# Layers: the attention rounds taken two at a time

## The diff under test

Nothing is computed otherwise. On TensorE rounds go in twos: the transposes of two rounds, then the scores of two rounds, then (in early rounds) `outputs` of the group before, then the values of two rounds. A transpose comes now four rounds behind its scores. The three other engines get the same order: `pt_out` of two rounds stand ahead of `exps`, `inverse` and `probabilities` of two rounds stand together, and the work between (`norms`, `rotated`, `y_out`, `residual`, `qk_transpose`, `project`, `h_transpose`) moves by a round or two. The transposes and values that are left over go into the first three slots.

```diff
+        def head(first, r):
+            return first + r // PAIRS, r % PAIRS
+        OUT_AT = {0: (0, 1), 2: (2, 3), 4: (4,), 6: (5,)}
...
 # TensorE
-                    for r in range(ROUNDS if g < GROUPS else NC):
-                        n, c = first + r // PAIRS, r % PAIRS
-                        if g < GROUPS:
-                            scores(n, c)
-                        if r < NC and g >= 1:
-                            outputs(HC * (g - 1) + NC + r)
-                        if g == GROUPS:
-                            continue
-                        if r >= 3:
-                            p_transpose(first + (r - 3) // PAIRS, (r - 3) % PAIRS)
+                    for r in range(0, ROUNDS, 2):
                         if r >= 4:
-                            values(first + (r - 4) // PAIRS, (r - 4) % PAIRS)
-                        if r in (4, 6):
-                            qk_transpose(first + 2 + (r - 4) // 2)
-                        if r in (9, 13):
-                            project(first + (r - 9) // PAIRS)
-                        if r in (13, 15) and following < UNITS:
-                            h_transpose(following + (r - 13) // 2)
+                            p_transpose(*head(first, r - 4)), p_transpose(*head(first, r - 3))
+                        scores(*head(first, r)), scores(*head(first, r + 1))
+                        if g >= 1:
+                            for j in OUT_AT.get(r, ()):
+                                outputs(HC * (g - 1) + NC + j)
+                        if r in (4, 10):
+                            qk_transpose(first + 2 + r // 10)
+                        if r in (8, 12):
+                            project(first + (r - 8) // PAIRS)
+                        if r == 14 and following < UNITS:
+                            h_transpose(following), h_transpose(following + 1)
+                        if r >= 4:
+                            values(*head(first, r - 4)), values(*head(first, r - 3))
...
-                        if k < 3:
-                            p_transpose(first + 3, 1 + k)
-                        if k < 4:
-                            values(first + 3, k)
+                        if k < 2:
+                            p_transpose(first + 3, 2 * k), p_transpose(first + 3, 2 * k + 1)
+                        if 1 <= k < 3:
+                            values(first + 3, 2 * k - 2), values(first + 3, 2 * k - 1)
...
 # ScalarE
-                        exps(first + r // PAIRS, r % PAIRS)
-                        if r >= 3:
-                            pt_out(first + (r - 3) // PAIRS, (r - 3) % PAIRS)
-                        if r in (4, 6):
-                            qk_out(first + 2 + (r - 4) // 2)
+                        if r >= 4 and r % 2 == 0:
+                            pt_out(*head(first, r - 4)), pt_out(*head(first, r - 3))
+                        exps(*head(first, r))
+                        if r in (4, 10):
+                            qk_out(first + 2 + r // 10)
...
 # VectorE
-                        minima(first + r // PAIRS, r % PAIRS)
                         if r in (8, 12):
                             o_split(first + (r - 8) // PAIRS)
-                        if r >= 1:
-                            inverse(first + (r - 1) // PAIRS, (r - 1) % PAIRS)
-                        if r == 0:
+                        if r == 8 and g >= 1:
+                            y_out(2 * g - 1)
+                        if r >= 2 and r % 2 == 0:
+                            inverse(*head(first, r - 2)), inverse(*head(first, r - 1))
+                        minima(*head(first, r))
+                        if r == 1:
                             norms(first // 2 + 1)
-                        if r in (2, 4):
-                            rotated(first + 2 + (r - 2) // 2)
-                        if r == 6 and g >= 1:
-                            y_out(2 * g - 1)
-                        if r in (10, 14):
-                            residual(first + (r - 10) // PAIRS)
+                        if r in (3, 7):
+                            rotated(first + 2 + r // 7)
+                        if r in (9, 13):
+                            residual(first + (r - 9) // PAIRS)
...
 # GpSimd
-                        if r >= 1:
-                            probabilities(first + (r - 1) // PAIRS, (r - 1) % PAIRS)
-                        if r == 7 and g >= 1:
+                        if r >= 2 and r % 2 == 0:
+                            probabilities(*head(first, r - 2)), probabilities(*head(first, r - 1))
+                        if r == 9 and g >= 1:
                             finish(first - 2), finish(first - 1)
```

More of the change, by code:

```diff
@@ L1238, in _ @@
                 first, following, m0 = QUAD * g, QUAD * (g + 1), HC * g
+                if g == GROUPS:
+                    for j in range(NC):
+                        outputs(HC * (g - 1) + NC + j)
+                    break
                 if g >= 0:
-                    for r in range(ROUNDS if g < GROUPS else NC):
-                        n, c = first + r // PAIRS, r % PAIRS
-                        if g < GROUPS:
-                            scores(n, c)
-                        if r < NC and g >= 1:
-                            outputs(HC * (g - 1) + NC + r)
-                        if g == GROUPS:
-                            continue
-                        if r >= 3:
-                            p_transpose(first + (r - 3) // PAIRS, (r - 3) % PAIRS)
-                        if r >= 4:
-                            values(first + (r - 4) // PAIRS, (r - 4) % PAIRS)
-                        if r in (4, 6):
-                            qk_transpose(first + 2 + (r - 4) // 2)
-                        if r in (9, 13):
-                            project(first + (r - 9) // PAIRS)
-                        if r in (13, 15) and following < UNITS:
-                            h_transpose(following + (r - 13) // 2)
-                if g == GROUPS:
-                    break
+                    for r in range(0, ROUNDS, 2):
+                        if r >= 4:
+                            p_transpose(*head(first, r - 4)), p_transpose(*head(first, r - 3))
+                        scores(*head(first, r)), scores(*head(first, r + 1))
+                        if g >= 1:
+                            for j in OUT_AT.get(r, ()):
+                                outputs(HC * (g - 1) + NC + j)
+                        if r in (4, 10):
[6 more added lines that the diff above has]
+                            values(*head(first, r - 4)), values(*head(first, r - 3))
                 for k in range(SLOTS):
@@ L1416, in _ @@
                             o_out(first + (r - 8) // PAIRS)
-                        exps(first + r // PAIRS, r % PAIRS)
-                        if r >= 3:
-                            pt_out(first + (r - 3) // PAIRS, (r - 3) % PAIRS)
-                        if r in (4, 6):
-                            qk_out(first + 2 + (r - 4) // 2)
-                        if r == 14 and ahead:
-                            h_out(following)
+                        if r >= 4 and r % 2 == 0:
[3 more added lines that the diff above has]
+                            qk_out(first + 2 + r // 10)
+                        if r == 15 and ahead:
+                            h_out(following), h_out(following + 1)
                         if g == GL - 1 and r in W_Q:
@@ L1433, in _ @@
                             o_out(first + 2)
[L1434 to L1437, removed]
+                        if k < 2:
+                            pt_out(first + 3, 2 * k), pt_out(first + 3, 2 * k + 1)
                     if k < HC and ahead:
@@ L1621, in _ @@
                         if r == 15 and ahead:
-                            h_split(following)
+                            h_split(following), h_split(following + 1)
                         if g == GL and r - 1 in W_1:
@@ L1629, in _ @@
                         if k == 0:
-                            inverse(first + 3, 3)
                             o_split(first + 2)
-                            if ahead:
-                                h_split(following + 1)
+                            inverse(first + 3, 2), inverse(first + 3, 3)
                             moments(first + 1)
@@ L1773, in _ @@
                 if g >= 0:
-                    probabilities(first + 3, 3)
+                    probabilities(first + 3, 2), probabilities(first + 3, 3)
                 for k in range(SLOTS):
```

## The computation

```python
h = shift_token(x)                       # half of the features from the token before
q, k, v = jnp.split(h @ wqkv, 3, axis=-1)        # 8 heads of 64
q, k = l2norm(q) * qs, l2norm(k) * ksc
q, k = rotary_xpos(q, k)
# windows of 128 queries; each sees its own window of keys and the one before
sim = einsum('bhwid,bhwjd->bhwij', 8 * bq, bk)   # 128 x 256
sim = where(mask, -max, sim)
attn = softmax(sim)
o = einsum('bhwij,bhwjd->bhwid', attn, bv)
x = x + o @ wo
h = layernorm(shift_token(x)) * lg + lb
a, g = jnp.split(h @ w1 + b1, 2, axis=-1)
x = x + (a * gelu(g)) @ w2 + b2
```

## The kernel as it stood

| what | before |
|---|---|
| median of three runs | 2362.71 us (2361.69 to 2371.12) |
| the profiled execution's own time | 2366.97 us |
| span of its profile | 2365.1 us |
| TensorE matmul busy | 1967.3 us, 83% of the span |
| VectorE busy | 1479.5 us, 63% |
| ScalarE busy | 1189.5 us, 50% |
| GpSimd busy | 1029.9 us, 44% |
| TensorE in the chain that ended last | 39% of the span |

### One profiled run, no edit

The page is one execution under the profiler, slowest core; times in us unless marked ns, Lnnn a source line. Parts: engine busy times, 40 slices in busy tenths (PEclk is TensorE's granted clock), DMA queues, the critical chain, the costliest instruction groups (busy, mean ns, idle before and its releaser), DMA issues.

```text
span 2365.1 us, 36446 instructions
## 1 busy us (share of the span) xinstructions
PE 1967.3 (83%) x12941; PEld 1407.0 (59%) x12941; DVE 1479.5 (63%) x3723; ACT 1189.5 (50%) x2717; POOL 1029.9 (44%) x788
## 2 busy tenths in 40 slices
PE   4569999998836889888888888876888888888887
PEld 3444454444424767667676766755676666757666
DVE  3678887777436557475674755664665756657474
ACT  0545556343325455554555555553645555455553
POOL 0314556464634344443443435443544435344452
PEclk6679999999957999999999998988999999999999
DMA  4000000110140000000000002010000000000000
GB/s 132 32 16 25 10 23 27 34 33 29 49 139 5 11 22 14 20 14 15 20 16 19 14 16 63 12 55 24 23 20 25 21 25 23 17 28 22 27 15 22
DMA packets 83406, 68.57 MB, mean 29 GB/s; under 512 B 10853, under 2 KB 79509, under 8 KB 83225
## 3 DMA queue, kind: packets, MB, share of 16 engines
q1 hardware_dynamic: 83224, 66.25, 9.2%
HBM read 45.22 MB, written 16.81 MB: 26 GB/s over the span
## 4 chain that ended last, share of the span: by engine, by line
PE 39%; DVE 14%; issue 6%; ACT 6%; DMA 5%; SPq 1%; POOL 0%; DVEq 0%; ACTq 0%; POOLq 0%
PE bank_A L1170 5%; PE bank_P L259 5%; PE bank_O L1193 5%; PE bank_T L1181 4%; PE bank_P L261 4%; PE bank_P L260 4%; DMA l_xs<-l_xs 4%; PE bank_T L1160 3%; PE bank_A L259 2%; PE bank_A L261 2%; PE bank_A L260 2%; ACT l_sm L1327 2%; DVE l_sm L1512 2%; ACT l_pt L1336 1%; DVE l_ra L91 1%
## 5 line engine op out<-in xcount | busy, mean ns | idle before, releaser
L1705 POOL TENSOR_TENSOR l_sm<-l_sm,l_rinv 128x512 f32<-128x512 f32 (+1 forms) x256 | 284.1, 1114 | 327.8 <-DVE l_rinv L1520 327.7
L1327 ACT ACTIVATE l_sm<-l_sm,l_nb 128x256 f32<-128x256 f32 (+1 forms) x512 | 249.0, 487 | 205.2 <-DVE l_nb L1512 204.8
L1512 DVE CUSTOM_DVE_ANT_0 l_sm<-bank_A,l_mask 128x256 f32<-128x256 f32 (+1 forms) x512 | 187.3, 402 | 232.8 <-PE bank_A L1170 232.1
L1693 POOL TENSOR_TENSOR l_t<-l_qk,l_tab 128x512 f32<-128x512 f32 x128 | 170.2, 1351 | 360.2 <-DVE l_ss L1479 328.5
L259 PE MATMUL bank_A<-l_f_hi,l_w_hi 128*114 128x256 f32 (+1 forms) x768 | 222.3, 289 | 3.5 <-DVE l_f_lo L1553 2.4
L1170 PE MATMUL bank_A<-l_kt,l_qt 64*128 64x256 f32 (+1 forms) x1024 | 184.4, 439 | 44.7 <-DVE l_nb L1512 44.7
L261 PE MATMUL bank_A<-l_f_hi,l_w_lo 128*114 128x256 f32 (+1 forms) x768 | 216.5, 282 | 0.0
L260 PE MATMUL bank_A<-l_f_lo,l_w_hi 128*114 128x256 f32 (+1 forms) x768 | 216.3, 282 | 0.0
L259 PE MATMUL bank_P<-l_wqkv_hi,l_h_hi 128*128 128x512 f32 x384 | 167.6, 436 | 54.3 <-ACT l_qk L1299 32.3
L1193 PE MATMUL bank_O<-l_pt,l_vt 128*64 128x128 f32 x1920 | 165.9, 290 | 48.0 <-DVE l_o_lo L1524 36.9
L1336 ACT COPY l_pt<-bank_T 128x512 f32<-128x512 f32 (+1 forms) x256 | 139.1, 543 | 132.5 <-PE bank_T L1181 132.5
(11 more groups left out here) (242 smaller groups left out, 5107.4 us busy)
## 6 DMA issues: line engine op xcount, KB each, us to landing
l_xs<-x_layers SPq DMA_DIRECT2D x64, 128.0 KB, 2.5
x<-in_x SPq DMA_DIRECT2D x8, 512.0 KB, 3.9
base_rows<-x SPq DMA_DIRECT2D x16, 256.0 KB, 2.1
x_layers<-x SPq DMA_DIRECT2D x16, 256.0 KB, 2.2
l_xs<-x_layers SPq DMA_DIRECT2D x64, 64.0 KB, 2.2
x_layers<-l_yb SPq DMA_DIRECT2D x32, 128.0 KB, 1.8
l_base<-base_rows SPq DMA_DIRECT2D x32, 128.0 KB, 2.6
out<-l_yb SPq DMA_DIRECT2D x32, 128.0 KB, 1.7
```

The source lines that it names most:

```text
L1327: eng.activation(row, row, ACT.Exp, bias=nb[:, R % SS, e:e + 1], scale=-1.0, accum_out=rsum[:, R % SS, e:e + 1]).then_inc(ex_ready, 1)
L1512: eng.tensor_tensor_reduce(sm[:, R % SS, e, 0:P * windows(n)], ps[:, 0:P * windows(n)], keep, 1.0, 3.0e38, ALU.add, ALU.min, nb[:, R % SS, ...
L1693: eng.tensor_tensor(dst[:, :, :, lo:lo + H2], src[:, :, :, hi:hi + H2], table[:, :, 1, lo:lo + H2].unsqueeze(2).to_broadcast([P, 2, LH, H2 ...
L1705: eng.tensor_tensor(row, row, rinv[:, R % SS, :].unsqueeze(2).to_broadcast([P, 2, P * windows(n)]), ALU.mult).then_inc(pn_ready, 1)
```

## Expected

The prediction took TensorE to bound the attention rounds. Its terms, 30 + 15 + 5 - 8 = 42 us less, gave 2321 us, with a range of 2285 to 2360 us and 0.76 for faster by over 0.5%.

## Measured

Faster: a run takes 3.2% less time than it did.

The changed kernel takes 2291.25 us (median of 4 runs, 2285.73 to 2294.09) against 2362.62 us before (median of 4, 2361.69 to 2371.12). The ratio is 0.9684, with a 95% interval of 0.9664 to 0.9704: 71 us less.

The account below looks back on a forecast made before the run.

Parts of the forecast that it names:

- 0.15 to 0.2 us less a round: TensorE's attention rounds: halving the changes of kind saves this in each of 256 rounds, 38 to 51 us, counted as 30.
- the discount for rounds in which another wait would hide the saving: TensorE's attention rounds: 38 to 51 us from fewer changes of kind counted as 30, since other waits hide some.
- Bank O: First values of a unit, waiting 32.1 us for VectorE's split: more work stands between, counted as 15 us less.
- The start of a group: Fourth scores waiting for minima behind `norms`, 35.5 us: moving `norms` mostly moves the hole, counted as 5 us less.
- The coarser steps: Pairs of rounds leave less slack for `rotated` and the copies of q and k, counted as 8 us lost.
- The strongest way to be slower: Group starts: hole 2 us longer, then lower clock; some 4 us in 16 groups, 2385 us; slower by over 0.5%: 0.11.

## Looking back

### Why the prediction was right, and where its sum was wrong

The forecast was 2321 us (2285 to 2360) and faster by more than 0.5%. The kernel took 2291.25 us: the direction and the range hold, but 42 us were forecast and 71 us came. The causes it named acted, the halved changes of kind first of all, but the four terms of its sum, 30, 15 and 5 us of gain and 8 us of loss, were all too small.

**The main cause: half as many changes of kind on TensorE.** This engine bounds the attention rounds. Each time it goes from scores to transposes, to values and back, it loses 0.19, 0.16 and 0.11 us: two rounds with nothing between took 3.62 us before and take 3.16 us now, with all that they compute unchanged. With the changed kernel's order on the other engines, and only TensorE's list alternating again, it took 2344.4 us, 53 us more, at 2 us less waiting and at most 15 us more loss by the clock: 38 us or more of the 71 us are these changes. The Trainium skill says why such a stop can be there (TensorEngine Tiling (Array Packing), Key Properties): changing the tiling mode, not just the tile, drains TensorE. The trace agrees as far as it goes: it shows the active rows and columns, 64*128 for scores, 128*128 for transposes and 128*64 for values, but not the mode itself; weight loads stop for 0.17 or 0.33 us at each such change, and four transposes are followed by transposes of other data, a change of kind without one of shape, after 0.49 us instead of 0.59 us. No run changed the shape alone, so that the price of a change is shown, and the drain as its reason is not.

- *0.15 to 0.2 us less a round, of which 30 us come through.* The step that failed is the discount for rounds in which another wait would hide the saving. The saving is 0.23 us a round, as streaming alone is faster than was estimated from the length of a single instruction (0.43 us for four transposes where 0.52 us was taken), and almost nothing of it is hidden: at least 38 us by the run above, and 43 us by 0.45 us in the 96 pairs of later rounds. The first two pairs of a group and its leftover transposes were regrouped too, and no run undid that.
- *Bank O, counted with 15 us.* The first values of a unit waited for VectorE's split of the unit before, 32.1 us in all, and that wait is gone. Counting half of it was wrong: in the kernel before, with only the first values of two units of each group one round later, the time was 2331.6 us, 31 us less (two changes of kind fewer a group may hold some 5 us of them).
- *The start of a group, counted with 5 us.* `norms`, the work on VectorE behind which this hole stands, went one round later, and the hole moved, as was said, from the fourth scores (3.31 us) to the first transposes (2.84 us). With `norms` put back in the changed kernel it took 2305.7 us, 14 us more: 13 us more of waits and a granted clock of 0.931 instead of 0.937. But this is the price in the new order only. The waits for minima and divisions together grew from 43.9 to 53.5 us by the change, and would be 66.6 us without this move.
- *The coarser steps, counted with 8 us of loss.* They cost more, and elsewhere than was said. The waits for `rotated` and for the copies of q and k, which were feared, stayed as they were (8.5 to 8.4 us and 9.7 to 9.7 us). Bank P takes it back: `project` waits 14.6 us for `y_out`, and the q, k, v products wait 49.9 us where it was 34.7 us. That is 30 us of waiting.
- *The sum.* The single prices don't add up to the gain, as each was taken in another order of work. The two traces as wholes do: from the first scores on, the layers took 1638.4 us before and 1562.4 us after, 76 us less. Of these 6 us are waits (236.8 to 230.9 us) and at most 9 us the clock (0.959 to 0.962 in the layers). So the new waits took back nearly all that bank O gave, and the remaining 61 us are work that streams better, in line with 3.9 us in each of 16 groups.
- *The strongest way to be slower* was that the first transposes, which need two divisions behind `norms`, make a hole 2 us longer and that TensorE sinks to its lower clock. It didn't come: in the second layer the hole is 2.7 to 2.8 us long where it was 3.0 to 3.3 us, and the mean granted clock rose from 0.932 to 0.937. Short waits of 0.16 to 0.37 us stand beside it in most groups. In one group, the eighth of the 16, it is 10.3 us long, where two of 1.6 and 4.7 us stood before.

### What to carry to other kernels

Where TensorE bounds a stage and its instructions alternate between array shapes, read the start-to-start spacing of each kind against that of a longer run of the same kind: the difference is the price of a change (here about 0.15 us, in float32 with four or eight products of each kind), and taking the independent steps two at a time halves it. Such regrouping moves waits too: look which bank or buffer gets more time between two owners (a gain to be counted in full where TensorE bounds) and which is now asked for earlier. Keep work that needs a bank from elsewhere behind the pair; asked for too early, it makes a hole, and time at the lower clock can follow. Price a part in the order in which it will run: the same move of `norms` is worth something else in another order.

### What the runs showed that was not expected

- A small move of one step can cost much. With the projection placed a little earlier, in an alternating order, its wait in most groups was 2.07 to 2.30 us, where it is 0.67 to 1.15 us in the changed kernel, and the time was 2400.5 us, 38 us longer than the kernel before. Its mean granted clock was 0.919, against 0.937 in the changed kernel. In 9 of 15 groups the clock falls within 1.4 us of the end of this wait, and behind the same wait of the changed kernel in none. The length of the wait doesn't decide it alone: in the other six groups, and behind a wait of 2.39 us in the changed kernel, the clock stays at 1, and most of the lower clock of this run lies elsewhere in the groups, for which no run shows the cause. The Trainium skill tells of two rates, 1.2 and 2.4 GHz, between which activity decides (TensorE: Matmul & The Clock Gate, What's actually happening); the trace agrees, as every stretch of lower clock in it is granted 0.5 and the others 1.
- All six orders have the same number of matmuls on TensorE (12941) and took 2291 to 2400 us. The busy share of PE doesn't tell them apart: it is 82 to 84% in all.
